# A two-block vision network on one core: the row scan's two parts joined by TensorE, a product moved to Pool, VectorE's orders changed, two products of zeros fewer

### What is the reference?

```python
lam = sigmoid(x @ Wl + bl); gr, gi = lam * cos(theta), lam * sin(theta)
ir, ii = (1 - lam) * inp2[..., 0], (1 - lam) * inp2[..., 1]   # inp2 = silu(x @ Wi + bi)
hr1, hi1 = _complex_scan(ir, ii, gr, gi)                      # along one axis
hr2, hi2 = _complex_scan(t(ir), t(ii), t(gr), t(gi))          # along the other
feat = concatenate([hr1 + t(hr2), hi1 + t(hi2)])
feat = (feat - mu) * rsqrt(var + 1e-05) * ln_g + ln_b
x = x + feat * gate @ Wo + bo                                 # gate = silu(x @ Wg + bg)
# each mixture
h = act(x @ w1[e] + b1[e]); y = h @ w2[e] + b2[e]
t = t + sum over e of combine[:, e] * y
```

### What does the change do?

1. In the scan stage TensorE copies the inputs IN_R and IN_I into PSUM banks 1 and 2 by products with the identity, and adds Q0 to the second image's half of them by two more; VectorE's addition (L845) is left out.
2. The product of S_R with its gate is made by Pool, that of S_I stays with VectorE, and each has its own semaphore.
3. TensorE's products of the gates with the bias of the layer norm go behind the products of the gated features. VectorE waits for them before it writes the new `x_tok`, and five warming products (`keep_warm`) are left out.
4. In the first mixture VectorE makes the low part of the last chunk after the weighing of expert 6 (the last but one), not before it.
5. In the second mixture the shuffle for expert e + 1 stands before the weighing of expert e.
6. At the start two half-width products of zeros are left out.

```diff
--- before.py
+++ after.py
@@ -212,13 +212,14 @@
         trig_in, trig_ready, rot_ready = sem("trig_in"), sem("trig_ready"), sem("rot_ready")
         z_in_psum, lam_act, silu_ready, gate_ready = (
             sem("z_in_psum"), sem("lam_act"), sem("silu_ready"), sem("gate_ready"))
+        residual_in_psum = sem("residual_in_psum")
         in_ready, row_scan_ready = sem("in_ready"), sem("row_scan_ready")
         lam_ready, input_turned = sem("lam_ready"), sem("input_turned")
         first_turned = sem("first_turned")
         in_copied, turned_by_pool, state_copied = sem("in_copied"), sem("turned_by_pool"), sem("state_copied")
         scanned, in_added, state_turned = sem("scanned"), sem("in_added"), sem("state_turned")
-        feat_ready, feat_in_psum, gated, wo_in_psum = (
-            sem("feat_ready"), sem("feat_in_psum"), sem("gated"), sem("wo_in_psum"))
+        feat_ready, feat_in_psum, (gated_pool, gated_dve), wo_in_psum = (
+            sem("feat_ready"), sem("feat_in_psum"), (sem("gated_pool"), sem("gated_dve")), sem("wo_in_psum"))
         feat_var, feat_std, feat_stats_ready = sem("feat_var"), sem("feat_std"), sem("feat_stats_ready")
         gates_in_psum, gates_ready = sem("gates_in_psum"), sem("gates_ready")
 
@@ -416,7 +417,10 @@
                 pool.wait_ge(state_copied, 1)
                 nc.gpsimd.tensor_tensor(awb(VI_S), abw(V_I), along_w(rot_s), ALU.mult).then_inc(turned_by_pool, 1)
                 nc.gpsimd.tensor_tensor(awb(VI_C), abw(V_I), along_w(rot_c), ALU.mult).then_inc(turned_by_pool, 1)
-                pool.wait_ge(gated, 2)
+                pool.wait_ge(feat_ready, 1)
+                pool.wait_ge(gate_ready, 1)
+                nc.gpsimd.tensor_tensor(slot(T1), slot(S_R), slot(GATE0), ALU.mult).then_inc(gated_pool, 1)
+                pool.wait_ge(gated_dve, 1)
                 split_low(6)
 
                 pool.wait_ge(ffn[1]["comb_ready"], 1)
@@ -792,14 +796,20 @@
                     weights_out(1, 1, False)
                     weigh(0, term[:, 0, :], 0)
                     for e in range(1, EXPERTS - 1):
-                        for n in range(e * chunks + 2, (e + 1) * chunks + 2):
+                        late = k == 0 and e == EXPERTS - 2
+                        for n in range(e * chunks + 2, (e + 1) * chunks + 2 - late):
                             low_part(n)
+                        if k == 1:
+                            weights_out(e + 1, (e + 1) % 2, True)
                         if e < EXPERTS - 2:
                             weigh(e, term[:, e % 2, :], e % 2, e - 1 if e >= 2 else None)
                         else:
                             for half in range(2):
                                 weigh(e, term[:, 0, pair(half)], 0, e - 1, pair(half))
-                        weights_out(e + 1, (e + 1) % 2, True)
+                        if late:
+                            low_part(EXPERTS * chunks - 1)
+                        if k == 0:
+                            weights_out(e + 1, (e + 1) % 2, True)
                     for n in range((EXPERTS - 1) * chunks + 2, EXPERTS * chunks):
                         low_part(n)
                     for half in range(2):
@@ -840,21 +850,18 @@
                 dve.wait_ge(turned_by_pool, 3)
                 dve.wait_ge(state_turned, 1)
                 nc.vector.tensor_tensor(slot(S_R), ps[:, 5, :], slot(VI_S), ALU.subtract).then_inc(state_turned, 1)
-                half = TOKENS // 2
-                dve.wait_ge(row_scan_ready, 1)
-                nc.vector.tensor_tensor(ps[:, 1:3, half:], ps[:, 1:3, half:], slot(Q0).rearrange("p (n t) -> p n t", n=2),
-                                        ALU.add).then_inc(in_added, 1)
                 dve.wait_ge(in_added, 1)
                 dve.wait_ge(state_turned, 3)
                 nc.vector.tensor_tensor(slot(S_R), ps[:, 1, :], slot(S_R), ALU.add).then_inc(feat_ready, 1)
                 dve.wait_ge(turned_by_pool, 4)
                 nc.vector.tensor_tensor(slot(S_I), ps[:, 6, :], slot(VI_C), ALU.add).then_inc(state_turned, 1)
+                dve.wait_ge(in_added, 2)
                 dve.wait_ge(state_turned, 4)
                 nc.vector.tensor_tensor(slot(S_I), ps[:, 2, :], slot(S_I), ALU.add).then_inc(feat_ready, 1)
                 dve.wait_ge(gate_ready, 2)
-                for g in range(2):
-                    dve.wait_ge(feat_ready, g + 1)
-                    nc.vector.tensor_tensor(slot((T1, T2)[g]), slot((S_R, S_I)[g]), slot(GATE0 + g), ALU.mult).then_inc(gated, 1)
+                dve.wait_ge(feat_ready, 2)
+                dve.wait_ge(turned_by_pool, 2)
+                nc.vector.tensor_tensor(slot(T2), slot(S_I), slot(GATE1), ALU.mult).then_inc(gated_dve, 1)
 
                 dve.wait_ge(feat_in_psum, 2)
                 for n in range(TILES):
@@ -872,6 +879,7 @@
                                                           ps[:, 0, tile(n)], ALU.mult, ALU.add)
                 dve.wait_ge(feat_std, 1)
                 link(nc.vector.reciprocal(rstd[:, :], std[:, :]))
+                dve.wait_ge(residual_in_psum, 1)
                 for n in range(TILES):
                     nc.vector.scalar_tensor_tensor(x_tok[:, n, :], x_norm[:, n, :], rstd[:, n:n + 1], ps[:, 3, tile(n)],
                                                    ALU.mult, ALU.add).then_inc(residual_ready, 1)
@@ -926,7 +934,6 @@
                                      skip_group_check=True)
 
                 zeros(9, TOKENS)
-                zeros(2, 2 * P)
                 pe.wait_ge(ld_id, 16)
                 turn_rows(0)
                 pe.wait_ge(ld_masks, 16)
@@ -1168,6 +1175,12 @@
                     return last
 
 
+                for n in range(2):
+                    pe.wait_ge(in_copied, n + 1)
+                    pe.wait_ge(input_turned, n + 1)
+                    nc.tensor.matmul(ps[:, 1 + n, :], ident[:, :], slot(IN_R + n), start=True, stop=False,
+                                     skip_group_check=True)
+
                 pe.wait_ge(bias_added, 2)
                 pe.wait_ge(gate_ready, 1)
                 nc.tensor.matmul(ps[:, 3, :], ident[:, :], x_bias[:, :, :].rearrange("p n c -> p (n c)"),
@@ -1177,8 +1190,11 @@
                 for g in range(2):
                     last = through_wo(4, g, slot(GATE0 + g), start=(g == 0))
                 last.then_inc(gates_in_psum, 1)
-                for g in range(2):
-                    through_wo(3, g, slot(GATE0 + g), start=False, wo=wo_bias)
+                half = TOKENS // 2
+                pe.wait_ge(row_scan_ready, 1)
+                for n in range(2):
+                    nc.tensor.matmul(ps[:, 1 + n, half:], ident[:, :], slot(Q0)[:, half * n:half * (n + 1)], start=False,
+                                     stop=True, skip_group_check=True).then_inc(in_added, 1)
 
                 for g in range(2):
                     pe.wait_ge(feat_ready, g + 1)
@@ -1187,12 +1203,15 @@
                                                    ident[:, :])
                     last.then_inc(feat_in_psum, 1)
                 for g in range(2):
-                    pe.wait_ge(gated, g + 1)
+                    pe.wait_ge((gated_pool, gated_dve)[g], 1)
                     last = through_wo(0, g, slot((T1, T2)[g]), start=(g == 0))
                 last.then_inc(wo_in_psum, 1)
-
-
-                keep_warm(10, 2)
+                for g in range(2):
+                    last = through_wo(3, g, slot(GATE0 + g), start=False, wo=wo_bias)
+                last.then_inc(residual_in_psum, 1)
+
+
+                keep_warm(5, 2)
                 pe.wait_ge(feat_var, 1)
                 keep_warm(8, 2)
                 for n in (1, 3):
```

### What does the profiler show before the change?

How to read it: one execution, slowest core, us unless ns; L and a number is a source line. 1 busy time by engine, 2 the same in 40 slices (tenths; PEclk the granted TensorE clock), 3 DMA queues, 4 the chain that set the end, 5 groups by cost and what they waited for, 6 DMA issues and landing times. The chain is left out here.

```text
span 143.7 us, 2345 instructions
## 1 busy us (share of the span) xinstructions
PE 130.9 (91%) x786; PEld 104.4 (73%) x786; DVE 111.1 (77%) x308; ACT 100.0 (70%) x179; POOL 69.5 (48%) x65
## 2 busy tenths in 40 slices
PE   5999989899999999977955789999999999999982
PEld 4855757678788888847734779887888888888871
DVE  1774799568869999997499999779978578577572
ACT  3497737687499999912796501669999889898800
POOL 7295597019105697560289633001999723033030
PEclk9999999999999999999999999999999999999999
DMA  4899999996000000000000000000000000000002
GB/s 107 174 318 407 406 409 405 403 408 260 14 0 5 0 0 0 0 0 2 5 0 2 0 0 0 0 5 0 0 0 0 2 0 0 7 0 0 0 0 73
DMA packets 4858, 12.25 MB, mean 85 GB/s; under 512 B 730, under 2 KB 2010, under 8 KB 4846
## 3 DMA queue, kind: packets, MB, share of 16 engines
q1 hardware_dynamic: 3694, 7.91, 16.2%
q0 software_dynamic: 1152, 4.19, 7.8%
HBM read 11.84 MB, written 0.26 MB: 84 GB/s over the span
## 5 line engine op out<-in xcount | busy, mean ns | idle before, releaser
L349 POOL TENSOR_TENSOR w_lo<-w_raw,w_hi 128x1024 fp32r<-128x1024 f32 x12 | 28.5, 2399 | 32.4 <-DVE comb_parts L755 20.6
L537 ACT ACTIVATE h_hi<-ps,col 128x512 fp32r<-128x512 f32 x48 | 34.5, 719 | 5.3 <-PE ps L1103 1.9
L538 ACT ACTIVATE ps<-ps,col 128x512 f32<-128x512 f32 x48 | 33.1, 689 | 0.0
L765 DVE TENSOR_TENSOR h_lo<-ps,h_hi 128x512 fp32r<-128x512 f32 x48 | 30.8, 681 | 1.1 <-ACT ps L538 0.5
L380 POOL TENSOR_TENSOR acc<-acc,term 128x512 f32<-128x512 f32 x10 | 13.0, 1296 | 16.1 <-DVE term L784 15.7
L784 DVE SCALAR_TENSOR_TENSOR term<-ps,col,weight_b 128x512 f32<-128x512 f32 (+1 forms) x20 | 12.5, 640 | 9.6 <-PE ps L891 9.4
L891 PE MATMUL ps<-h_lo,w_hi 128*128 128x512 f32 x48 | 19.1, 399 | 0.6 <-DVE h_lo L765 0.6
L887 PE MATMUL ps<-h_hi,w_hi 128*128 128x512 f32 x48 | 19.1, 397 | 0.0
L1099 PE MATMUL ps<-x_hi,w_hi 128*128 128x512 f32 x48 | 19.0, 397 | 0.0
L1103 PE MATMUL ps<-x_lo,w_hi 128*128 128x512 f32 x48 | 19.0, 395 | 0.0
L1100 PE MATMUL ps<-x_hi,w_lo 128*128 128x512 f32 x48 | 18.7, 389 | 0.0
(11 more groups left out here) (192 smaller groups left out, 243.9 us busy)
## 6 DMA issues: line engine op xcount, KB each, us to landing
w_raw<-in_ffn_w SPq DMA_DIRECT2D x12, 512.0 KB, 17.5
w_hi<-in_ffn_w POOLq DMA_DIRECT2D x8, 512.0 KB, 15.2
conv_raw<-in_conv_w SPq DMA_DIRECT2D x1, 448.0 KB, 12.6
attn_raw<-in_attn_w SPq DMA_DIRECT2D x1, 320.0 KB, 3.4
x_tok<-in_x SPq DMA_DIRECT2D x1, 256.0 KB, 2.6
out<-x_tok SPq DMA_DIRECT2D x2, 128.0 KB, 1.8
row<-in_rows SPq DMA_DIRECT2D x1, 140.0 KB, 3.8
ident<-in_identity SPq DMA_DIRECT2D x1, 64.0 KB, 2.7
```

What stands on the lines that cost most here:

```text
L349: nc.gpsimd.tensor_tensor(w_lo[:, u, :], w_raw[:, u, :], w_hi[:, u, :].bitcast(F32), ALU.subtract).then_inc(w_lo_ready, 1)
L537: nc.scalar.activation(h_hi[:, n % H_SLOTS, :], bank, func, bias=bias).then_inc(f["h_ready"], 1)
L538: nc.scalar.activation(bank, bank, func, bias=bias).then_inc(f["h_whole"], 1)
L765: nc.vector.tensor_tensor(h_lo[:, n % H_SLOTS, :], ps[:, H_BANKS[n % H_RING], :], h_hi[:, n % H_SLOTS, :].bitcast(F32), ALU.subtract).then ...
```

### What were the times without the change?

| what | value |
|---|---|
| time, median of 3 runs | 145.12 us (145.07 to 145.24) |
| time of the profiled execution | 145.48 us |
| its span | 143.7 us |
| PE busy | 130.9 us (91%) |
| DVE busy | 111.1 us (77%) |
| ACT busy | 100.0 us (70%) |
| POOL busy | 69.5 us (48%) |

### What was expected?

It took the chain to run through TensorE at the mixtures and VectorE and TensorE by turns between stages; hand-over gains 0.3 + 0.45 + 0.55 + 0.1 = 1.4 us off gave 143.7 us, from 143.1 to 144.5.

### Did it help?

The kernel now needs 0.52% less time.

The changed kernel takes 144.01 us (median of 22, 143.78 to 145.77) against 145.12 us (median of 22, 144.93 to 145.64). The ratio is 0.9948 with a 95% interval of 0.9928 to 0.9967, so it is faster by half a percent, clear of the noise: by some 0.75 us on average and by 1.1 us between the medians. The two differ because the executions of the changed kernel fall into two groups: 16 lie between 143.78 and 144.47 us (median 143.95) with a mean granted TensorE clock of 0.998 to 1.000, and 6 between 145.52 and 145.77 us (median 145.6) with 0.988. Executions with a clock of 0.998 or more are called undisturbed here. The profiled execution is one of the first group: 144.06 us, span 142.2 us; that of before took 145.48 us, span 143.7 us, at a clock of 1.0 too.

What follows compares the result with a forecast made beforehand.

Steps and rivals of the forecast that it cites:

- First mixture's end: End of first mixture: sixth weighing goes 0.64 us earlier, TensorE's 0.78 wait for Pool moves to the seventh; about 0.45 off.
- Second mixture's end: Second mixture: 0.74 us shuffle goes into VectorE's idle time, last two low parts start 0.64 earlier; 0.55 off.
- Start: Kernel start, TensorE: two half-width products of zeros fewer give about 0.42 us, counted as 0.3 since the clock may be low.
- Scan stage: Scan stage: VectorE 0.35 us earlier, but bias instructions put TensorE's turning of rows about 0.35 later; 0.1 off kept.

### Why was the prediction right in its direction and most of its parts, and 0.3 us too low?

The prediction was 143.7 us (143.1 to 144.5) from 145.12, and the measured median is 144.01. The main cause of the gain is the order of VectorE's work at the two mixtures' ends. With the old order back in the first mixture alone the kernel took 144.47 us in its undisturbed executions (granted clock 0.998 or more), and with the old order in the second alone 144.61 us, against 143.95: 0.5 and 0.66 us, together as much as the 1.1 us between the medians.

- First mixture's end, forecast 0.45 off because TensorE's wait of 0.78 us for Pool's accumulation would go and the last weighing would stay: right, 0.5 by the time and 0.42 by the traces (new tokens 0.75 earlier, of which 0.33 is from the start). The delayed low part does make TensorE wait 0.42 us for it, but the last weighing waits for VectorE's own work before it and doesn't move against it.
- Second mixture's end, forecast 0.55 off because the shuffle of 0.74 us would go into idle time: right in its mechanism, 0.66 us. The traces show 0.64 (last tokens 1.40 earlier, the weighing of expert 6 only 0.76). TensorE's wait of 0.37 us and all of the late restart went, not most of it.
- Start, forecast 0.3 off for two products of zeros fewer: too large on average. With the two put back the undisturbed executions took 144.13 us, 0.18 more than the changed kernel. The forecast also put the first transpose at 5.7 us, where the trace has 5.88. The profile of before shows an execution in which TensorE's clock rose late, so that products of 512 columns stood 0.43 us apart and their spacing halved only at about 7 us. In the profile with the zeros put back, the last four products of zeros, two of them half wide, took 0.94 us together instead of 1.48, and there the two extra ones are nearly free. The price was read from one execution and applied to all. The Trainium skill says this in "TensorE: Matmul & The Clock Gate", section "What's actually happening": TensorE starts throttled, and the moment of its release differs from run to run of the same kernel. By that rule, the traces agree: of two kernels with the same start, one profile shows a rise before 5 us, the other after 6.8 us.
- Scan stage, forecast 0.1 off because TensorE's later queue (the 16 bias instructions, 1.95 us, now behind the gated products) takes back what VectorE wins: right in its mechanism, and the number came out partly by luck. Counted from the first long scan, the new tokens are written 0.30 us earlier (forecast 0.35), and the turning of rows comes 0.25 later (forecast 0.35). How a turning that is later gives 0.1 the forecast doesn't say. The start of the second mixture comes 0.05 earlier all the same (16.99 us from the first scan to it, 17.04 before). With the whole stage put back the kernel took 144.04 us, 0.1 more, without its executions at a clock of 0.976. With only the bias products put back into the 1.15 us of idle time before the turning, it took 143.12 us, so that this one placement cost 0.83 us.
- What the prediction left out: it took TensorE's clock in the scan stage as full, because it was so in the profiled execution. In 6 of 22 executions of the changed kernel it was not, and these took 1.65 us more (145.6 against 143.95). On the average of all 22 that is 0.45 us, but on the median only 0.06, so it is not what the forecast is off by. The traces of two such executions (of kernels with the same scan stage) show the granted clock at 0.50 from 84 to 86 us, behind a stretch in which TensorE was busy 0.66 of 2 us. There the gated products, the bias products and the warming products stand in a row and VectorE waits for them. In the kernel before 28 of 35 executions also had a clock under 0.99. None of these was profiled; with its scan stage put back into the changed kernel the one fall in a profile began near 75 us, in the 3.1 us in which TensorE waits for ScalarE, and executions at 0.987 or 0.988 took no more than the single one at 1.0. The change filled that gap with copies and left two waits (1.15 and 0.73 us) just ahead of the products that matter. On average no gain of the scan rearrangement is measured: with it 144.44 us mean of 22, with the old stage 144.45 of 12.
- The step that failed is the base of the sum. The forecast took 1.4 us off the median of 145.12, but it had read that 1.4 from an execution of 145.48. The two profiled executions differ by 1.42 (145.48 and 144.06), and the parts as measured in undisturbed executions add up to 0.18 + 0.5 + 0.66 + 0.1 = 1.44. The median moved by 1.11. The profiled execution of before was of a rarer, longer kind: its clock never fell, and such executions took a median of 145.49 against 145.08 for the others, 1.54 and 1.13 above the changed kernel's 143.95. That they are the longer ones fits a clock that also rose late at the start. With eleven products of zeros in both, the same early product of the attention (the low part of the rows by the high part of the weights) starts at 9.17 us in that profile and at 8.66 in the one in which the clock rose before 5 us. That is 0.51 us, enough for the difference of 0.41. But no second profile of before was taken, so this is argued and not shown.

Was it the two waits that make the clock fall late? With nine warming products (products that nobody reads) put into them all 6 executions stayed at 143.87 to 144.38 us at a clock of 0.999 or 1.0, and with the bias products in the first wait all 4 at 143.00 to 143.19. Among the kernels with both waits left open 17 of 58 executions had the fall. Ten in a row without one would come about once in 30 times if nothing had changed. That is support, but not proof. The executions are few, the two kernels ran on another chip than those with both waits open, as far as the chip is recorded, and it isn't known which of the two waits is the one that matters. Nor do the waits decide it alone, since most executions with both open keep their clock. In the two profiles with the late fall the clock had risen before 5 us at the start; in the six others, those of the two kernels with a filled wait among them, it rose after 5.5 us. Whether the moment of the rise decides which executions are hit no run tests.

### What carries over to other kernels?

Move the work that only fills an order, such as a shuffle for the next step, into the wait before the work that needs the last result: at a tail 0.7 us of VectorE's time gave 0.66 us. When work is moved off a chain, look at what queue it joins: products that need nothing late belong in the idle time ahead of the chain's next input, not behind it, even if the waiting engine comes to them early. And read more than one execution's time and clock: a sum of gains that is read from one long execution doesn't come off the median of shorter ones. Where TensorE's idle time stands next to products on the critical path, the clock can fall there too: here that came with 1.65 us more in 6 of 22 executions.

### What did the runs show of the hardware beyond that?

- The mean granted clock of an execution says nothing about its cost by itself: at 0.988 the kernel before took 144.8 to 145.2 us, less than at 1.0 (145.2 to 145.7), and the changed kernel 145.6 instead of 143.95. In the profiles that caught a fall it lay between 75 and 82 us with the old scan stage and between 83 and 87 us with the new one.
- The record of the granted clock can read 1.00 while TensorE is at its lower level: in the first 10 us of the kernel before it reads 1.00, but the products of 512 columns at the start stand 0.43 us apart from the second on, and later ones 0.23. That is the same factor as between products of 128 columns where the record reads 0.50 (0.21 apart) and where it reads 1.00 (0.11). The Trainium skill warns of this under "Seeing it yourself" in "TensorE: Matmul & The Clock Gate": such records have been seen to be unreliable and should be cross-checked. The trace agrees, the spacing of products being the check.
- Filling TensorE's waits with nine products that nobody reads moved none of the marks behind them by more than 0.05 us.
